# A recommendation tower on one core: middle tables looked up by groups of rows, between the units of the matmuls

## The chip, the cores and the metric

The kernel runs on one core of a Trainium2 chip. The time is the device time of one execution in microseconds; the lower, the better. The engines of a core work side by side, each through its own instructions in order, and wait for each other by semaphores: TensorE (PE, with weight loads shown apart as PEld), VectorE (DVE), ScalarE (ACT), GpSimd (POOL) and SyncE (SP, which here only issues DMAs).

## The reference

A batch of 2048 rows holds 32 ids each and 16 dense numbers. Each id picks one row of 64 floats from a table of its own. Three tables have 125000 rows (large), eight have 12500 (middle), and 21 have 1000 or 1250 (small).

```python
e = jnp.stack([tbl_0[ids[:, 0]], ..., tbl_31[ids[:, 31]]], axis=1)   # 2048 x 32 x 64
s = jnp.sum(e, axis=-1)                      # 2048 x 32
z = s[:, ROW] * s[:, COL]                    # all 496 pairs of fields
h = jnp.concatenate([z, dense_ctx], axis=1)  # 2048 x 512
h = jnp.maximum(h @ W_top1 + b_top1, 0.0)    # 512 -> 512
h = jnp.maximum(h @ W_top2 + b_top2, 0.0)    # 512 -> 256
y = h @ W_top3                               # 256 -> 1
```

Only the sum of an embedding row is used, so a table can be reduced to one number per row before anything is looked up.

## The kernel before

The batch lies as 16 tiles of 128 rows; four tiles are a group (512 rows), four groups are the batch. All of it stays on one core, in float32 where it counts.

Each field is reached in one of three ways. **Large** tables are gathered: GpSimd issues one indirect DMA for each field and tile (`gather`, 128 rows of 64 floats), and VectorE sums the rows (`big_rows`). **Small** tables are loaded whole (four chunks of 1.6 MB), summed row by row by VectorE into `sums`, split into three bf16 parts (`split_small`), and looked up by matmuls. An id is written as 20 or 16 times a high digit, plus a low digit. TensorE computes squared distances between digits and all possible digits (`small_dist`, into the banks `psD`), ScalarE turns them into indicators that are 1 at the right digit and 0 elsewhere (`indicator`): "hots" for the high digit, masks for the low one. `small_pick` multiplies hots by the parts, which gives for each batch row all sums with its high digit, and `small_take` on VectorE multiplies these by the mask and adds them up. **Middle** tables go the same way, one table after the other, each over the whole batch: SyncE loads one half of every row into one of four slots, GpSimd adds the other half into it by a DMA that accumulates (`add_half_rows`), and VectorE sums and splits (`mid_sums`). Then `mid_dist` makes four hots and four masks, `mid_pick` does four picks of 48 matmuls in all, and `mid_take` four products and one sum.

The digits themselves and their squares come from VectorE at the start (`features`), are transposed on TensorE into `featAT` and `featBT`, and feed the distances.

The 512 columns of `h` are ordered so that the first 256 (`early`) need only small fields and two large ones, and the last 256 (`late`) the rest. **Phase 1** computes layer 1 over the early columns: 16 units (4 groups by 4 blocks of 128 outputs, `layer1`), each of two float32 matmuls, stored in `h1part`. The middle lookups of the first tables are threaded between these units, those of the others follow behind. **Phase 2** does for each group four units of layer 1 over the late columns (`late_z` makes them, `transposes` turns them, `add_half` adds the early part, ScalarE does the relu), two units of layer 2 (`layer2`) and layer 3 (`layer3`, 8 matmuls of one column). It can start only when all eight middle tables are looked up for the first group, which is when the last table's picks have begun.

The order on every engine is the order in which the code is written. What releases a step is a count on a semaphore: `picked` and `taken` for lookups, `zE_ready`, `zL_body` and `zL_ready` for columns of `h`, `h_done` for units of the layers, `mid_summed` for tables.

Lines that come up below: L306 gather, L316 accumulating DMA, L531 to L540 `mid_sums`, L548 and L556 middle products and sums, L518 to L524 `small_take`, L573 `big_rows`, L642 `add_half`, L615 the largest product of `late_body`, L759 `mid_pick`, L777 transposes, L800 layer 1, L809 layer 2, L820 layer 3, L649 sums of the small tables, L472 the first digit step.

## Time and profile before

| | us |
|---|---|
| median of 3 runs | 251.84 (247.21, 251.84, 255.24) |
| the profiled execution's own time | 247.21 |
| its span, first to last instruction | 245.4 |
| PE, DVE, ACT, POOL busy | 186.3, 135.2, 99.5, 59.1 |
| mean granted TensorE clock | 0.867 of 2.4 GHz |

The execution's own time holds 1.8 us beside the span. The busy times are of the whole span and don't add up, since the engines work side by side. The profiled execution is the fastest of the three.

### The profile page before, as it was taken

What the parts mean: (1) busy time and instruction counts of PE and PEld (TensorE: products, weight loads), DVE (VectorE), ACT (ScalarE), POOL (GpSimd) and SP (SyncE); (2) the same over time, 40 slices, a digit from 0 to 9 for tenths busy, and PEclk for the clock granted to TensorE, in tenths of its full rate; (3) what the DMA queues carried; (4) which work ended last, traced back from release to release, by engine and by line L of the source; (5) the groups of instructions that cost most, each with busy time, mean ns of one, the idle gap of its engine ahead of it and who ended that gap; (6) DMA issues with size and microseconds to landing.
All of it is one profiled execution on the core that took longest, in us unless ns stands there. A gap on an engine that the chain in (4) does not pass through costs nothing.

```text
span 245.4 us, 3631 instructions
## 1 busy us (share of the span) xinstructions
PE 186.3 (76%) x1484; PEld 109.2 (45%) x1484; DVE 135.2 (55%) x227; ACT 99.5 (41%) x188; POOL 59.1 (24%) x64
## 2 busy tenths in 40 slices
PE   0394549985999507796995459647699999999995
PEld 0142014763585204544454436526545645645543
DVE  1899910675079518292939799797963130240310
...
GB/s 191 402 409 393 382 405 311 300 215 81 0 5 101 247 325 151 313 239 301 269 253 310 180 172 3 0 1 3 0 0 1 0 0 3 0 0 0 0 3 1
DMA packets 6977, 36.63 MB, mean 149 GB/s; under 512 B 1904, under 2 KB 2032, under 8 KB 5296
## 3 DMA queue, kind: packets, MB, share of 16 engines
q0 software_dynamic: 3712, 14.42, 28.4%
...
q10 hardware_dynamic: 224, 0.69, 1.0%
...
HBM read 36.38 MB, written 0.01 MB: 148 GB/s over the span
## 4 chain that ended last, share of the span: by engine, by line
PE 62%; DVE 20%; issue 6%; POOL 5%; DMA 3%; ACT 2%; another core or an unknown queue 1%; SPq 0%; DVEq 0%; ACTq 0%
PE psH L800 21%; PE psH L809 11%; PE psD L715 7%; DVE msums L531 6%; PE psL L759 6%; PE psL L745 5%; POOL rows L306 4%; DVE prods L548 4%; DVE s L556 4%; PE psL L820 3%; PE psZ L777 3%; DMA q_sb<-in_qconst 2%; PE psH L698 2%; PE psD L726 1%; DVE s L573 1%
## 5 line engine op out<-in xcount | busy, mean ns | idle before, releaser
L800 PE MATMUL psH<-zT,w_sb 128*128 128x512 f32 x128 | 63.3, 630 | 0.4 <-ACT zT L393 0.4
L306 POOL DMA_INDIRECT rows<-in_big,ids_sb x48 | 47.5, 990 | 18.8 <-issue 14.3
L759 PE MATMUL psL<-mparts,hotm 128*128 128x98 bf16 x384 | 24.7, 230 | 21.4 <-DVE prods L548 21.4
L800 PEld LDWEIGHTS psH<-zT,w_sb 128*128 128x128 f32 x128 | 24.9, 202 | 24.6 <-issue 22.7
L759 PEld LDWEIGHTS psL<-mparts,hotm 128*128 128x128 bf16 x384 | 22.4, 111 | 24.0 <-DVE prods L548 23.0
L642 DVE TENSOR_TENSOR lot<-psH,lot 128x512 f32<-128x512 f32 x16 | 11.1, 692 | 36.5 <-PE psH L800 36.5
L809 PE MATMUL psH<-lot,w_sb 128*128 128x512 f32 x64 | 28.6, 592 | 0.0
L715 PE MATMUL psD<-featAT,hotc_sb 96*128 96x512 bf16 x44 | 20.5, 537 | 10.5 <-issue 9.1
L531 DVE TENSOR_REDUCE msums<-slots 128x98 f32<-128x3136 f32 x8 | 27.3, 3418 | 0.2
L548 DVE TENSOR_TENSOR prods<-psL,maskm 128x392 f32<-128x392 f32 x32 | 17.4, 563 | 17.6 <-PE psL L759 15.2
L364 ACT ACTIVATE maskm<-psD 128x392 bf16<-128x392 f32 x32 | 13.8, 500 | 28.0 <-PE psD L731 27.1
L316 POOL DMA_DIRECT2D slots<-in_mid x8 | 10.5, 1309 | 58.5 <-PE psL L745 37.3
L518 DVE TENSOR_TENSOR prods<-psL,masks 128x376 f32<-128x376 f32 x16 | 8.6, 548 | 24.3 <-PE psL L745 24.2
L364 ACT ACTIVATE hotm<-psD 128x512 bf16<-128x512 f32 x32 | 17.0, 607 | 12.3 <-DVE prods L548 7.2
L426 ACT ACTIVATE lot<-lot 128x512 f32<-128x512 f32 x16 | 10.1, 629 | 26.0 <-DVE lot L642 26.0
L777 PE MATMUL psZ<-ident,area 128*128 128x128 f32 x48 | 8.8, 313 | 12.7 <-DVE area L585 11.9
L809 PEld LDWEIGHTS psH<-lot,w_sb 128*128 128x128 f32 x64 | 11.9, 190 | 13.9 <-issue 13.2
L393 ACT ACTIVATE zT<-psZ 128x512 f32<-128x512 f32 x12 | 7.1, 593 | 22.3 <-PE psZ L777 22.3
L400 ACT ACTIVATE lot<-psH,b_sb 128x512 f32<-128x512 f32 x16 | 11.0, 687 | 12.4 <-PE psH L800 12.3
L364 ACT ACTIVATE area<-psD 128x512 bf16<-128x512 f32 x22 | 11.9, 612 | 6.8 <-PE psD L715 4.1
L777 PEld LDWEIGHTS psZ<-ident,area 128*128 128x128 f32 x48 | 6.5, 160 | 18.1 <-DVE area L585 11.2
L715 PEld LDWEIGHTS psD<-featAT,hotc_sb 96*128 96x128 bf16 x44 | 4.0, 104 | 21.5 <-issue 16.4
...
## 6 DMA issues: line engine op xcount, KB each, us to landing
...
```

Source lines behind the costliest of these rows:

```text
L306: pool.indirect_dma_start(out=rows[:, f, t, :], out_offset=None, in_=big[f], in_offset=bass.IndirectOffsetOnAxis(ap=ids_sb[:, t, NSTREAM + ...
L364: act.activation(dst, src, ACT.Relu, bias=1.0, scale=-1.0).then_inc(hot_done, 1)
L400: act.activation(h1part[:, u, m, :], psH[:, (MT1 * u + m) % 2, :], ACT.Identity, bias=b1_sb[:, m:m + 1]).then_inc(part_copied, 1)
L531: v.reduce_sum(ms, slots[:, k % NSLOT, :].rearrange("p (r d) -> p r d", d=DH), axis=AX.X).then_inc(mid_summed, 1)
L548: v.tensor_tensor(prodm[:, tt, :], psL[:, n % 2, 0:GT * QM].rearrange("p (t q) -> p t q", t=GT), maskm[:, k % 2, tt, :], ALU.mult).then_in ...
L642: v.tensor_tensor(h1T[:, g % 2, m, :], psH[:, n % 2, :], h1part[:, g, m, :], ALU.add).then_inc(h1_added, 1)
L715: t_.matmul(o, hotc_sb[:, i * P:(i + 1) * P], featAT[:, g * GB:(g + 1) * GB], start=True, stop=True).then_inc(dist_done, 1)
L745: last = t_.matmul(psL[:, n % 2, c0:c1], hots[g][:, k, t * P:(t + 1) * P], parts[:, i, c0:c1], start=(i == 0), stop=(i == 2))
L759: last = t_.matmul(psL[:, n % 2, t * QM:(t + 1) * QM], hotm[:, k % 2, c:c + P], mparts[:, k % 2, i, :], start=(i == 0), stop=(i == 2))
L777: last = t_.transpose(z_bank(u, c)[:, t * P:(t + 1) * P], z[:, t, c * P:(c + 1) * P], ident[:, :])
L800: last = t_.matmul(psH[:, n % 2, :], w1_sb[:, k0 + c, m * P:(m + 1) * P], zT[:, u % 2, c, :], start=(c == 0), stop=(c == KE - 1))
L809: last = t_.matmul(psH[:, n % 2, :], w2_sb[:, c, m * P:(m + 1) * P], h1T[:, g % 2, c, :], start=(c == 0), stop=(c == MT1 - 1))
```

## The change

**Which tables are loaded.** Five middle tables are loaded (`NMID = 5`), the other three are gathered like the large ones, so six fields are gathered in 96 DMAs where there were 48. Two of the six are needed for the early columns, four for the late ones (`rows_last`). Gathers go in fours (`four`: one field, one group), each four behind a wait for a count of the other engines. Two of the five tables are still loaded by halves with an accumulating DMA; three are loaded in two plain pieces of 49 rows each, and VectorE sums each piece as soon as it's there. There are five slots.

**Lookups by groups.** A middle lookup is now of one table and one group: one hot (`mid_dist`), one pick of 12 matmuls (`mid_pick`) and one take (`mid_take`). There are 20: the five of group 0 between the last units of phase 1, the five of group g+1 between the units of group g in phase 2. There are no masks for them: the take is four instructions on VectorE, one for each tile, that compare a row of numbers (`iota`) with the low digit (`lom`), multiply by the pick and add up, with the sum as a second output (`accum_out`).

**The rest.** The parts of a split are no longer copied: the upper half of each float32 word is read as bf16 (`upper`), so a split is two subtractions. All 16 small picks come ahead of phase 1, with a ring of four banks, two of them the banks of the layers (`psH`), so layer 1 waits for the last small take. The early columns are made for groups 0, 1, 2, 3 apart. Layer 2 is turned: `h1T` is the stationary side and the weights move, 16 matmuls of 256 columns for a group in place of 8 of 512, and its result has the batch on the partitions. Layer 3 is done on VectorE (`outputs`: one addition of the bias for two tiles, then one instruction for each tile with relu, product and sum); its bias and weights are loaded once the slots are free. The squares of the digits of the last 12 tiles are made on GpSimd, three instructions for each of the two digits.

```diff
+
+NMID = 5
+NFIRST = 2
+HOT_RING = 10
+ADDED = (0, 1)
+NSLOT = 5
+SLOTS_OF = ((0,), (1,), (2, 3), (4, 2), (3, 0))
...
+GATHERED = LARGE + MIDDLE[NMID:]
+NSMALL, NBIG = len(SMALL), len(GATHERED)
 NSTREAM = NSMALL + NMID
-ORDER = SMALL + LARGE + MIDDLE
+ORDER = SMALL + GATHERED[:NFIRST] + MIDDLE[:NMID] + GATHERED[NFIRST:]
 BIG0 = NSMALL
-MID0 = NSMALL + NBIG
-assert (NSMALL, NBIG, NMID) == (21, 3, 8)
...
+        def upper(x):
+            return x.bitcast(BF16).rearrange("p (c h) -> p c h", h=2)[:, :, 1]
+        parts = [upper(wide[:, :]), upper(wrest[:, :]), wlast[:, :]]
+        mparts = [[upper(msums[:, r, :]), upper(mrest[:, r, :]), mlast[:, r, :]] for r in range(NMID)]
...
+            def mid_half(k, i):
+                sp.dma_start(slots[:, SLOTS_OF[k][i], :], mids[k][:, i, :]).then_inc(d_mid[k][i], 16)
+            places = [(k, i) for k in range(NMID) for i in range(len(SLOTS_OF[k]))]
+            for n, (k, i) in enumerate(places):
+                if n == NSLOT - 1:
                     sp.wait_ge(featT_done, len(FEAT_BANKS))
-                if k >= NSLOT:
-                    sp.wait_ge(mid_summed, k - NSLOT + 1)
-                sp.dma_start(slots[:, k % NSLOT, :], mids[k][:, 0, :]).then_inc(d_half[k % NSLOT], 16)
-                if k == 0:
-                    sp.dma_start(dense_sb[:, :, :], dense).then_inc(d_dense, 16)
-                    sp.dma_start(b1_sb[:, :], b1).then_inc(d_vec, 16)
-                    sp.dma_start(b2_sb[:, :], b2).then_inc(d_vec, 16)
-                    sp.dma_start(w3_sb[:, :], w3).then_inc(d_vec, 16)
+                if n >= NSLOT:
+                    sp.wait_ge(mid_summed, n - NSLOT + 1)
+                if k not in ADDED:
+                    mid_half(k, i)
+                if n == 3:
                     sp.dma_start(w1_sb[:, :, :], w1).then_inc(d_w1, 16)
-                if k == NSLOT:
                     sp.dma_start(w2_sb[:, :, :], w2).then_inc(d_w2, 16)
-            sp.wait_ge(y_copied, 1)
+            sp.wait_ge(mid_summed, PIECES)
+            sp.dma_start(b2_sb, b2).then_inc(d_last, 16)
+            sp.dma_start(w3_sb, w3).then_inc(d_last, 16)
...
+            def four(f, g):
+                for t in range(g * GT, (g + 1) * GT):
                     gather(f, t)
-            for t in range(TILES // 2, TILES // 2 + GT):
-                gather(0, t)
-            add_half_rows(0)
-            add_half_rows(1)
-
+            four(0, 0)
+            t0, nt = FEAT_BATCHES[1]
+            steps = 0
+            for ft, digits in ((featA, high_ready), (featB, low_ready)):
+                x, x1, x2 = (ft[:, t0:t0 + nt, i * NSTREAM:(i + 1) * NSTREAM] for i in range(3))
+                sq = squares[:, t0:t0 + nt, :]
+                pool.wait_ge(digits, 1)
+                if steps:
+                    pool.wait_ge(feat_ready, 3)
+                nc.gpsimd.tensor_tensor(sq, x, x, ALU.mult).then_inc(pool_chain, 1)
+                pool.wait_ge(pool_chain, steps + 1)
+                nc.gpsimd.tensor_copy(x1, sq).then_inc(pool_chain, 1)
...
+            pool.wait_ge(dist_done, 24)
+            four(0, 1)
+            pool.wait_ge(dist_done, 33)
+            four(1, 1)
...
             pool.wait_ge(picked, SMALL_PICKS)
-            add_half_rows(2)
-            for t in range(TILES // 2 + GT, TILES):
...
-            for k in range(6, NMID):
-                add_half_rows(k)
+            step = 0
+            for g in range(GROUPS):
+                if g == 1:
+                    pool.wait_ge(zE_ready, 2)
+                if g == 2:
+                    pool.wait_ge(mid_summed, PIECES)
+                    step = l1_done(GROUPS - 1) + 1
+                for f in range(NFIRST, NBIG):
+                    if step:
+                        pool.wait_ge(h_done, step if g >= 2 else min(step, l1_done(GROUPS - 1)))
+                    four(f, g)
+                    step += 2 if g == 0 else 1 + (f - NFIRST) % 2
 
...
+            def mid_sum(k, i):
+                r = slots[:, SLOTS_OF[k][i], :]
+                if k in ADDED:
+                    dve.wait_ge(d_added[k], 16)
+                    v.reduce_sum(msums[:, k, :], r.rearrange("p (r d) -> p r d", d=DH), axis=AX.X).then_inc(mid_summed, 1)
+                else:
+                    dve.wait_ge(d_mid[k][i], 16)
+                    v.reduce_sum(msums[:, k, i * QM // 2:(i + 1) * QM // 2], r.rearrange("p (r d) -> p r d", d=D),
+                                 axis=AX.X).then_inc(mid_summed, 1)
+            def mid_parts(k):
+                dve.wait_ge(mid_summed, SUMMED_AFTER[k])
+                link(v.tensor_tensor(mrest[:, k, :], msums[:, k, :], mparts[k][0], ALU.subtract))
+                v.tensor_tensor(mlast[:, k, :], mrest[:, k, :], mparts[k][1], ALU.subtract).then_inc(mparts_ready, 1)
...
+            def mid_take(j):
+                g, k = divmod(j, NMID)
+                n = SMALL_PICKS + j
...
-            def mid_take(k):
...
+                dve.wait_ge(taken, n - 1)
+                for t in range(GT):
+                    tile = g * GT + t
+                    last = v.scalar_tensor_tensor(out=unread[:, n % 2, t, :], in0=iota, scalar=lom[:, tile, k:k + 1],
+                                                  in1=psL[:, n % 2, t * QM:(t + 1) * QM],
+                                                  op0=ALU.is_equal, op1=ALU.mult,
+                                                  accum_out=s[:, tile, MID0 + k:MID0 + k + 1])
+                last.then_inc(taken, 1)
...
                 tt = slice(g * GT, (g + 1) * GT)
-                by_one(zL[:, :, L_31:EARLY], tt, 0, 31, 31).then_inc(zL_ready, 1)
+                for f in range(NFIRST, NBIG):
+                    dve.wait_ge(d_big[f][g], 16 * GT)
...
+                    return
+                v.tensor_tensor(h2[:, m, :, :], psH[:, n % 2, :].rearrange("p (t j) -> p t j", t=2),
+                                b2_sb.unsqueeze(1).to_broadcast([P, 2, H2]), ALU.add).then_inc(h2_ready, 1)
+                dve.wait_ge(h2_ready, u + 1)
+                for t in (0, 1):
+                    tile = g * GT + 2 * m + t
+                    v.scalar_tensor_tensor(out=h2[:, m, t, :], in0=h2[:, m, t, :], scalar=0.0, in1=w3_sb,
+                                           op0=ALU.max, op1=ALU.mult,
+                                           accum_out=y_sb[:, tile:tile + 1]).then_inc(y_made, 1)
...
             small_take(0)
+            mid_sum(2, 0)
             small_take(1)
+            mid_sum(2, 1)
+            small_take(2)
             dve.wait_ge(d_dense, 16)
-            early_small(first)
-            big_rows(0, 0, 2)
-            big_rows(1, 0, 2)
-            early_big(first)
-            small_take(2)
+            early_small(slice(0, GT))
+            early_group(0)
             small_take(3)
+            early_small(slice(GT, 2 * GT))
...
+            mid_parts(2)
             early_small(second)
-            mid_sums(0)
-            big_rows(0, 2, 4)
-            big_rows(1, 2, 4)
-            early_big(second)
-            mid_sums(1)
+            mid_sum(0, 0)
+            mid_parts(0)
+            mid_sum(1, 0)
+            mid_parts(1)
+            early_group(2)
+            mid_sum(3, 0)
+            early_group(3)
+            mid_sum(3, 1)
+            mid_parts(3)
             mid_take(0)
-            for k in range(2, NMID):
-                mid_sums(k)
-                mid_take(k - 1)
-                if k == NMID - 2:
-                    big_rows(2, 0, 4)
-            late_body(0)
-            last_take()
+            mid_take(1)
+            mid_sum(4, 0)
+            mid_take(2)
+            mid_take(3)
+            mid_sum(4, 1)
+            mid_parts(4)
+            mid_take(4)
...
+                    if g + 1 < GROUPS:
+                        for k in TAKES_BESIDE[m]:
+                            mid_take((g + 1) * NMID + k)
+                if g + 1 < GROUPS:
+                    late_z(g + 1)
+                outputs(g, 0)
+                outputs(g, 1)
...
+            def layer2(g, m, t0, t1):
                 n = l1_done(GROUPS + g) + m
-                h_bank_free(n)
-                for c in range(MT1):
...
-            def layer3(g):
-                if g == 0:
-
-                    pe.wait_ge(taken, mid_picks(NMID))
-                pe.wait_ge(h2_ready, MT2 * (g + 1))
-                for t in range(GT):
-                    for c in range(MT2):
...
+                for t in range(t0, t1):
+                    for c in range(MT1):
+                        pe.wait_ge(h1_ready, h1_pieces(g, c, m))
+                        b = (2 * m + t) * P
+                        last = t_.matmul(out_bank(g, m, t), h1T[:, g % 2, c, b:b + P],
+                                         w2_sb[:, c, :], start=(c == 0), stop=(c == MT1 - 1))
...
-            for n_p in range(2 * GT + 2):
+            for n_p in range(SMALL_PICKS):
                 small_pick(*divmod(n_p, GT))
-                for n_d in (AHEAD + 2 * n_p, AHEAD + 2 * n_p + 1):
+                for n_d in range(AHEAD + 2 * n_p, min(AHEAD + 2 * n_p + 2, SMALL_HOTS)):
...
-                    for k, i in mid_hots_beside(g, m):
-                        mid_dist(k, i)
+                    for j in hots_beside(g, m):
+                        mid_dist(j)
...
+                    for j in first_picks(g, m):
+                        mid_pick(j)
...
                 for m in range(MT1):
                     layer1(GROUPS + g, m)
-                    if m == 0 and g >= 1:
-                        layer3(g - 1)
-                layer2(g, 0)
+                    if g + 1 < GROUPS:
+                        for k in TAKES_BESIDE[m]:
+                            mid_pick((g + 1) * NMID + k)
+                    for j in late_hot(g, m):
+                        mid_dist(j)
+                layer2(g, 0, 0, 2)
+                for j in late_hot(g, MT1):
+                    mid_dist(j)
                 if g + 1 < GROUPS:
-                    for c in range(KE):
-                        transposes(GROUPS + g + 1, c)
-                layer2(g, 1)
-            layer3(GROUPS - 1)
+                    transposes(GROUPS + g + 1, 0)
+                layer2(g, 1, 0, 1)
+                if g + 1 < GROUPS:
+                    transposes(GROUPS + g + 1, 1)
+                layer2(g, 1, 1, 2)
```

TensorE in phase 2, one group. The rows of the kernel before are the first group: layer 1 (L800), layer 2 (L809), the transposes of the next group (L777) and, behind the next group's first unit, layer 3 (L820).

```order
L800 MATMUL psH<-zT,w_sb 128x512 x8
L809 MATMUL psH<-lot,w_sb 128x512 x4
L777 MATMUL psZ<-ident,area 128x128 x4
L777 MATMUL psD<-ident,area 128x128 x4
L809 MATMUL psH<-lot,w_sb 128x512 x4
L800 MATMUL psH<-zT,w_sb 128x512 x2
L820 MATMUL psL<-w_sb,slots 128x1 x8
```

The same place in the changed kernel, from the last unit of layer 1 of the second group on (L926). L860 is a hot of a middle table, L939 layer 2 turned, L901 the transposes.

```order
L860 MATMUL psD<-featAT,hotc_sb 128x512
L939 MATMUL psH<-w_sb,lot 128x256 x8
L860 MATMUL psD<-featAT,hotc_sb 128x512
L901 MATMUL psZ<-ident,area 128x128 x4
L939 MATMUL psH<-w_sb,lot 128x256 x4
L901 MATMUL psZ<-ident,area 128x128 x4
L939 MATMUL psH<-w_sb,lot 128x256 x4
L926 MATMUL psH<-mask_z,w_sb 128x512 x2
```

Layer 3 is gone from TensorE, hots (and, between the units of layer 1, picks) have come in, and the second transposes have moved behind half of a unit of layer 2.

VectorE from the small takes to the first late columns. Before, the small takes (L518 to L524) of two groups stand together, then the early columns:

```order
L518 TENSOR_TENSOR prods<-psL,masks 128x376 x4
L522 TENSOR_REDUCE s<-prods 128x4x10
L524 TENSOR_REDUCE s<-prods 128x4x11
L518 TENSOR_TENSOR prods<-psL,masks 128x376 x4
L522 TENSOR_REDUCE s<-prods 128x4x10
L524 TENSOR_REDUCE s<-prods 128x4x11
L596 COPY area<-dense_sb 128x8x16
```

In the changed kernel (L608 to L614 the takes, L625 the sum of one piece of a table):

```order
L608 TENSOR_TENSOR prods<-psL,mask_z 128x376 x2
L608 TENSOR_TENSOR prods<-psH,mask_z 128x376 x2
L612 TENSOR_REDUCE s<-prods 128x4x10
L614 TENSOR_REDUCE s<-prods 128x4x11
L625 TENSOR_REDUCE msums<-slots 128x49
L608 TENSOR_TENSOR prods<-psL,mask_z 128x376 x2
L608 TENSOR_TENSOR prods<-psH,mask_z 128x376 x2
```

Between the takes stands a piece of a middle table, which was summed behind all of them.

VectorE in phase 2 of the changed kernel, one group (L736 the addition of the early part, L641 the takes, L663 to L707 the next group's late columns, L762 and L767 the outputs), where before only four additions and the late columns stood:

```order
L736 TENSOR_TENSOR lot<-psH,lot 128x512
L641 SCALAR_TENSOR_TENSOR unread,s<-q_sb,lom,psL 128x98 x8
L736 TENSOR_TENSOR lot<-psH,lot 128x512
L641 SCALAR_TENSOR_TENSOR unread,s<-q_sb,lom,psL 128x98 x4
L736 TENSOR_TENSOR lot<-psH,lot 128x512
L641 SCALAR_TENSOR_TENSOR unread,s<-q_sb,lom,psL 128x98 x4
L736 TENSOR_TENSOR lot<-psH,lot 128x256 x2
L641 SCALAR_TENSOR_TENSOR unread,s<-q_sb,lom,psL 128x98 x4
L663 TENSOR_TENSOR area<-s 128x4x13
L698 TENSOR_TENSOR area<-s 128x4x115
L707 TENSOR_REDUCE s<-prods 128x4x4
```

Twenty takes' instructions and, behind the late columns, six of the outputs have come to VectorE in each of the first three groups.

## Rows read from the trace of the kernel before

**Rows 1.** The page: span, instructions, and busy time of each engine.

```profile
span 245.4 us, 3631 instructions
...
PE 186.3 (76%) x1484; PEld 109.2 (45%) x1484; DVE 135.2 (55%) x227; ACT 99.5 (41%) x188; POOL 59.1 (24%) x64
```

**Rows 2.** Stretches of the span: busy time by engine, granted clock (PEclk), DMA share, GB/s.

```profile
60.00:62.00 2.00, 2.00 (x7) 1.52 (x8) 0.00 (x0) 0.98 (x3) 0.00 (x0) 0.50 0.00 0
...
80.00:90.00 10.00, 3.42 (x16) 1.30 (x14) 3.93 (x6) 2.99 (x6) 7.55 (x8) 0.89 1.02 308
160.00:170.00 10.00, 5.18 (x60) 4.08 (x61) 8.60 (x11) 2.73 (x7) 0.00 (x0) 0.81 0.00 1
190.00:200.00 10.00, 10.00 (x37) 5.45 (x36) 2.70 (x9) 1.95 (x3) 0.00 (x0) 1.00 0.00 1
```

**Rows 3.** The chain that ended last: start us, us, what.

```profile
18.19 2.67 PE psH L698 x12
...
40.34 0.97 PE psL L745 x33
...
90.03 2.39 DMA rows<-in_big,ids_sb
...
117.07 0.70 PE psL L759 x12
117.77 0.44 PE psD L726 x2
...
162.38 3.43 DVE msums L531
...
176.72 0.60 ACT zT L393
177.46 7.11 PE psH L800 x16
184.57 3.43 PE psH L809 x8
188.00 0.44 PE psZ L777 x4
...
194.03 1.68 PE psL L820 x16
...
241.40 1.96 PE psL L820 x16
```

**Rows 4.** VectorE in order of time, to 58 us: start us, us, what.

```profile
15.03 13.39 DVE L649 TENSOR_REDUCE sums<-lot 128x49 f32<-128x3136 f32 x4
...
46.40 0.99 DVE L522 TENSOR_REDUCE s<-prods 128x40 f32<-128x800 f32 x1
...
48.22 1.00 DVE L518 TENSOR_TENSOR prods<-psL,masks 128x376 f32<-128x376 f32 x2
...
53.51 0.23 DVE L596 COPY area<-dense_sb 128x128 f32<-128x128 f32 x1
...
55.97 1.41 DVE L573 TENSOR_REDUCE s<-rows 128x8 f32<-128x512 f32 x2
```

**Rows 5.** Groups of instructions: busy us, mean ns of one, idle before and what ended it.

```profile
L531 DVE TENSOR_REDUCE msums<-slots 128x98 f32<-128x3136 f32 x8 | 27.3, 3418 | 0.2
...
L642 DVE TENSOR_TENSOR lot<-psH,lot 128x512 f32<-128x512 f32 x16 | 11.1, 692 | 36.5 <-PE psH L800 36.5
...
L540 DVE TENSOR_TENSOR mparts<-rest,mparts 128x98 bf16<-128x98 f32 x8 | 2.1, 261 | 0.3
```

**Rows 6.** Single shapes on VectorE and GpSimd: busy us, mean ns of one.

```profile
L472 DVE SCALAR_TENSOR_TENSOR slots<-ids_sb,q_sb 128x348 f32<-128x348 int32 x1 | 0.5, 514 | 0.0
...
L472 DVE SCALAR_TENSOR_TENSOR slots<-ids_sb,q_sb 128x116 f32<-128x116 int32 x1 | 0.3, 279 | 5.0 <-DMA q_sb<-in_qconst 5.0
```

**Rows 7.** GpSimd in order of time: start us, us, what.

```profile
1.58 0.28 POOL L300 TENSOR_SCALAR_AFFINE_SELECT ident<-ident 128x128 f32<-128x128 f32 x1
...
27.47 0.94 POOL L306 DMA_INDIRECT rows<-in_big,ids_sb  x1 [0.30 <-issue]
```

479 lines of the change are left out of this document (236 added, 243 removed).

## The prediction

> **What bounds the kernel now.** I read the page first for the shares [rows 1], then the stretches, then the chain. TensorE looks like the bound by its share, 186.3 of 245.4 us, but the stretches say otherwise. From 190 us on it is busy all the time at full clock; from 80 to 90 us it works 3.42 of 10 us, and from 160 to 170 us 5.18, with VectorE at 8.60 [rows 2]. The chain says why: at 90.03 it goes through gathered rows, which the third group's early columns wait for while GpSimd issues DMAs one by one; at 162.38 it goes through the sum of a middle table [rows 3]. So the kernel has a first part that VectorE and the gathers set, until 177.46 us, and phase 2, which TensorE alone sets, about 66 us. The reader is to see that phase 2 waits for all eight tables over the whole batch, although its first group needs only a quarter of the lookups.
>
> **The first part, up to 46.4 us.** Digits, 36 indicators and the first four small picks stand in the same order. The first pick starts at 40.34 [rows 3] behind TensorE's and ScalarE's work, while VectorE has the small tables summed at 28.4 [rows 4] and only their split to do. What the change saves there (three long digit steps fewer for each digit, a shorter split) is hidden by this idle time: 0. GpSimd's squares start behind four gathers, near 11.5 us. No row shows such an instruction: the nearest GpSimd row is 0.28 us for 128 elements [rows 7], so 312 elements are 0.3 to 0.7 us; a gather's 0.94 us is the other end. Six are 2 to 6 us, done by 14 to 18 us, and the last transposes that need them run at 18.19 us [rows 3]. I take 0, and up to 4 us for the range. The GPSIMD Engine Reference of the Trainium skill (§3.1) puts a two-input GpSimd instruction at 2.6 cycles per element and at twice VectorE's time; an estimate by it is 0.7 us and some dispatch for each of the four, which also hides.
>
> **VectorE from 46.4 us to phase 2.** From here the change makes VectorE one long list, and nothing else can be late for long. Its members, with durations:
> - four times the two sums behind small products, 46.40 to 48.22: 1.82 each, 7.3
> - 12 more small products, 0.50 each [rows 4]: 6.0
> - eight sums of 3136 elements (two tables by halves, three in two pieces), 3.42 each [rows 5]: 27.4. Before it was eight as well: three tables leave, three are summed in two pieces of the same size. Four of them are now ahead of group 2's columns.
> - early columns of small fields: 53.51 to 55.97 for eight tiles [rows 4], 2.5; two more for four tiles, 1.5 each by the elements: 5.5
> - two gathered fields and the last early columns for four tiles, 1.2 (a sum of eight tiles is 0.70 [rows 4], of four 0.43): 4.8 for four groups
> - five splits of two subtractions at 0.26 [rows 5], with their links 0.55: 2.8
> - five takes of four instructions. An instruction over 98 elements is 0.26 [rows 5], which is the lower end. The second output has no row. The upper end is 0.6, as if it cost another instruction and a wait. I take 0.36, near the lower end since it is the same number of elements and the sum leaves no second pass over them: 1.45 a take, 7.3
> - group 0's late columns: 0.9 for the two products (460 elements and 52, at 1.04 ns an element and 0.16 each, the slope and the rest of the sums' rows), 1.2 for 1024 gathered elements (800 take 0.99 [rows 4]), 1.5 for eight narrow products: 3.7
>
> Sum 64.8. It waits for TensorE three times: the picks 0 and 1 stand behind the third group's units (some 1.5 each), and pick 4 needs the last split (0.8): 3.9. So the late columns are ready at 46.4 + 64.8 + 3.9 = 115.1 us. TensorE has units of phase 1 for 16 x 1.72 = 27.5 us, starting near 67.4, where the list has its last small product, which frees the banks, and 5 picks, so it is never the last. The gathers are early enough: fours take 5 us (1.25 each [rows 7]), those for groups 2 and 3 are issued by 67 us and needed at 83 and 88, so the wait that [rows 2] show from 80 to 90 us is gone.
>
> Transposes (0.44) and the copy (0.60) [rows 3] with 0.2 of signalling: the second half of the first unit starts at 116.3, its first half is done by then, so phase 2 starts in effect at 115.5, in place of 177.46: 62 us earlier.
>
> **Phase 2, TensorE.** A unit of layer 1 is 1.72 (half of layer 2 is twice the matmuls and 3.43; four units by their own row are 7.11, 1.78 each with the start); transposes are 0.44 [rows 3]. Turned, layer 2 moves 256 columns 16 times in place of 512 columns 8 times: the same columns, 6.86 for a group. Twice the weight loads: layer 3 of before, 16 loads with one column each, takes 1.68, 0.105 each [rows 3], under the 0.213 that 256 columns take, so they hide: 0. A pick is 0.70, a hot 0.22 [rows 3].
> - groups 0 and 1: 6.88 + 6.86 + 0.88 + 5 x 0.70 + 5 x 0.22 = 19.2
> - group 2 (no hots): 18.1; group 3 (no picks, no transposes): 13.7
>
> Sum 70.2, against 65.9 before (layer 3, 4 x 1.68, is gone; 15 picks have come). VectorE in such a group: additions 3 x 0.69 + 2 x 0.42 = 2.9, takes 7.3, late columns 3.7, outputs 2 x (0.69 + 2 x 0.5) = 3.4, together 17.3 of 19.2. I followed one group in order: the add is due at 1.7, takes 0 and 1 end at 5.4, pick 2 (which needs take 0's bank) runs at 5.1, the third unit at 6.0, the last at 8.6 to 10.4; take 4 ends at 12.8, the late columns at 16.4; the transposes ask for the first of them at 15.0 and the rest at 17.1; the outputs are done at 20.9, just as the next group's first unit ends. No stall, with 0.7 to 1.5 us in hand.
>
> After the stall at the end of phase 1 the clock is at half, 1.2 GHz, for a few us, as at 60 us, where the granted clock is 0.50 [rows 2]: 1.0. Behind the last matmul: an addition of 256 columns, one instruction of relu, product and sum, 0.4 to 0.5 each, then the same 2.0 us from there to the end of the span (243.36 to 245.4 [rows 3]) less ScalarE's copy: 2.9.
>
> Sum: 115.5 + 70.2 + 1.0 + 2.9 = 189.6 span, and 1.8 around it: **191.4** against the profiled 247.21. The median of the three runs is 1.9% above that execution; I take half of that as lasting: **194**.
>
> **A rule against it.** The final instruction of layer 3 has two float32 sources in SBUF and a running sum. The trace has such an instruction without the sum: 348 elements 0.514, 116 elements 0.279, so 1.0 ns an element, one a cycle [rows 6]. The Vector Engine (DVE) Microarchitecture Reference of the Trainium skill (§7) says that this form with two non-bf16 SBUF sources halves throughput, for want of a port for the accumulator; the row agrees only for the form without a sum, where nothing is halved. By the rule 256 elements are 0.69 in place of 0.42, 1.1 us more in each group of VectorE and 0.3 at the end: 194.3, with the margin in phase 2 nearly gone.
>
> **Rivals.**
> - *VectorE becomes the bound of phase 2* (0.2). For it: 17.3 of 19.2 us is thin, and the sum as a second output is unmeasured. At 0.6 an instruction a take is 2.4: 4.8 more before phase 2, and 22.1 a group against 19.2, 19.2 and 18.1, 9.7 more. 194 + 14.5 = 208. Against it: the gain per element of these instructions is small and they don't depend on each other.
> - *Picks slower by the step of two* (0.1). The moving parts are now every second bf16 value. If 98 columns took twice as long, 15 picks cost 0.7 more each, half of which phase 2 shows on top of VectorE's slack: 200 to 204.
> - *The early chain is late* (0.1). Squares at 0.94 each, or a first chunk that lands late among the loads: 4 us, 198.
> - *The cheap ends* (0.07). Takes at 0.26 each, no loss of clock: 1.8 + 1.0 less, 189 to 191; with the fastest execution's level, 186.
> - *Slower than before* (0.03): the gathers. 96 of them, and the last 32 can start only after the tables are summed, 1.7 us into phase 2; they must land before group 3's late columns, 53 us in. That decides from (53 - 2) / 32 = 1.55 us for a gather; the row has 0.94 and a gap of 0.30, 1.25 [rows 7]. From 3.4 us each phase 2 grows by 58 us and the kernel is slower than before, near 252. Against it: those gathers meet no table loads, and even under full load [rows 2] the rows stay near 1.25.
> - *The units don't wait less*: if the order didn't do what it says, phase 2 would start near 177 again; the order of the changed kernel rules it out.
>
> **How the numbers follow.** The forecast has 0.5, with its own range 188 to 199. The range that holds 8 in 10 reaches down to 185, into the cheap ends and the fast runs, and up to 208, to the rival of VectorE. Every case but one is faster by far more than 2%, about what a measurement of this kernel can tell from no change: faster 0.96, same 0.01, slower 0.03.
>
> **What the profile would show.** Right: first unit over late columns near 115 us, VectorE over 9.5 of 10 us from 60 to 115, TensorE over 9.5 from there on at full clock, eight table sums done by 109, takes' instructions near 0.3 us. Wrong: waits of TensorE on takes or late columns in phase 2 (first rival), picks over 0.8 us at full clock (second), the first pick behind 42 us (third), VectorE waiting for gathered rows in late columns (the slow one). What would make it wrong beyond these is a wait that the order hides: a bank or a slot that comes free later than I followed.

## The result, and the profile after

The changed kernel takes **221.5 us** (median of 12 runs, 218.96 to 225.76) against 247.35 for the kernel before (12 runs): ratio 0.892, 95% interval 0.888 to 0.896. Six of the 12 executions, the profiled one among them, were over 1.5% above the fastest, and the ratio leaves such executions of either kernel out. The forecast was 194, range 185 to 208. The direction was right, the size wrong: 27 us of the expected gain are missing.

The page of the changed kernel (profiled execution 222.39 us), with the chain's shares by engine:

```profile
span 220.4 us, 3248 instructions
...
PE 162.7 (74%) x1200; PEld 97.8 (44%) x1200; DVE 131.0 (59%) x381; ACT 75.2 (34%) x139; POOL 99.7 (45%) x112
...
PE 48%; another core or an unknown queue 18%; issue 13%; ACT 11%; DVE 8%; ACTq 0%; DVEq 0%
```

A kernel on one core has no other core to wait for: 18% of the chain, some 40 us, are waits whose releaser the profile does not find. VectorE in order of time shows where (in square brackets the idle time before, and what ended it, with "remote" for another core or an unknown queue; L608 is a product behind a small pick, L641 a take, L736 the addition that opens a group of phase 2):

```profile
36.70 1.01 DVE L608 TENSOR_TENSOR prods<-psL,mask_z 128x376 f32<-128x376 f32 x2 [9.03 <-remote]
...
105.06 0.32 DVE L641 SCALAR_TENSOR_TENSOR unread<-q_sb,lom,psL 128x98 bf16<-128x98 f32 x1 [9.56 <-remote]
...
118.59 0.32 DVE L641 SCALAR_TENSOR_TENSOR unread<-q_sb,lom,psL 128x98 bf16<-128x98 f32 x1 [12.49 <-remote]
...
136.94 0.69 DVE L736 TENSOR_TENSOR lot<-psH,lot 128x512 f32<-128x512 f32 x1 [3.10 <-PE psH L926]
...
162.89 0.69 DVE L736 TENSOR_TENSOR lot<-psH,lot 128x512 f32<-128x512 f32 x1 [0.28 <-PE psH L926]
...
188.02 0.69 DVE L736 TENSOR_TENSOR lot<-psH,lot 128x512 f32<-128x512 f32 x1 [0.28 <-PE psH L926]
...
205.62 0.69 DVE L736 TENSOR_TENSOR lot<-psH,lot 128x512 f32<-128x512 f32 x1 [0.28 <-PE psH L926]
```

Six of the eight table sums and their splits are over at 95.5; by the terms of the forecast this place was due at 92.8 (115.1 less its late columns, takes, last two sums, last split and waits). Then two takes wait 9.56 and 12.49 us. Groups 0 and 1 of phase 2 take 26.0 and 25.1 us from addition to addition, group 2 takes 17.6. All engines from 102 us on show what a "remote" wait looks like:

```profile
102.13 0.20 PE L887 MATMUL psL<-mlast,hotm 128*128 128x98 bf16 x1
...
102.40 1.88 PE L926 MATMUL psH<-mask_z,w_sb 128*128 128x512 f32 x4
...
104.11 0.60 PE L901 MATMUL psZ<-ident,area 128*128 128x128 f32 x4
...
104.63 0.95 POOL L382 DMA_INDIRECT prods<-in_big,ids_sb  x1 [0.30 <-issue]
...
105.79 0.60 ACT L465 ACTIVATE hotm<-psD 128x512 bf16<-128x512 f32 x1 [3.21 <-remote]
...
110.03 0.69 ACT L499 ACTIVATE lot<-psH,b_sb 128x512 f32<-128x512 f32 x1 [3.65 <-remote]
...
114.63 0.95 POOL L382 DMA_INDIRECT prods<-in_big,ids_sb  x1 [0.30 <-issue]
115.73 0.60 ACT L492 ACTIVATE mask_z<-psZ 128x512 f32<-128x512 f32 x1 [5.01 <-remote]
...
116.38 2.07 PE L926 MATMUL psH<-mask_z,w_sb 128*128 128x512 f32 x2 [10.21 <-ACT mask_z L492]
```

The records have the pick for take 0 done at 102.3, the unit at 104.3, the transposes at 104.7 and the pick for take 1 at 105.2. Their users start at 105.06, 110.03, 115.73 and 118.59: TensorE's signals arrive one by one, 2.7 to 13.4 us late, while GpSimd issues gathers without a pause. The last of them comes 3.0 us after the last gather of this row ended (115.58). ScalarE's signal at 116.33 is taken by TensorE at once, at 116.38. The lateness builds up along a row of gathers: this one starts at 95.88, and ScalarE still copied units within 0.1 us of their end at 97.53, 99.47 and 101.41, beside its first five. Away from these waits, stretches and durations are near the forecast, and answer to [rows 2, 5] (stretches, then groups):

```profile
80.00:90.00 10.00, 10.00 (x31) 4.56 (x29) 9.79 (x11) 5.18 (x9) 7.56 (x9) 1.00 0.56 187
...
190.00:200.00 10.00, 10.00 (x68) 6.91 (x67) 8.29 (x44) 2.01 (x5) 0.00 (x0) 1.00 0.01 2
```

```profile
L625 DVE TENSOR_REDUCE msums<-slots 128x49 f32<-128x3136 f32 x6 | 20.5, 3416 | 0.1
L641 DVE SCALAR_TENSOR_TENSOR unread<-q_sb,lom,psL 128x98 bf16<-128x98 f32 x80 | 20.2, 312 | 32.8 <-remote 31.2 <-PE psL L887 1.6
...
L767 DVE SCALAR_TENSOR_TENSOR slots<-slots 128x256 f32<-128x256 f32 x14 | 5.4, 422 | 0.2
```

Of 32.8 us that VectorE waited ahead of takes, 31.2 have no known releaser.

### The profile page after: what moved, and what is told of

It is laid out like the page before. It is cut to its first block, busy times and chain, and to the rows that moved or that the text cites. A ratio compares the mean times of both kernels' runs of the same rounds, so it can differ in the third digit from the quotient of the medians.

```text
span 220.4 us, 3248 instructions
## 1 busy us (share of the span) xinstructions
PE 162.7 (74%) x1200; PEld 97.8 (44%) x1200; DVE 131.0 (59%) x381; ACT 75.2 (34%) x139; POOL 99.7 (45%) x112
## 4 chain that ended last, share of the span: by engine, by line
PE 48%; another core or an unknown queue 18%; issue 13%; ACT 11%; DVE 8%; ACTq 0%; DVEq 0%
PE psH L926 21%; PE psH L939 11%; PE psL L887 4%; PE psD L850 3%; ACT area L465 3%; PE psZ L901 3%; DVE prods L608 2%; ACT lot L499 2%; ACT mask_z L492 2%; DVE unread L641 1%; PE psL L873 1%; DVE s L614 1%; PE psD L860 1%; ACT hotm L465 1%
## 5 line engine op out<-in xcount | busy, mean ns | idle before, releaser
L926 PE MATMUL psH<-mask_z,w_sb 128*128 128x512 f32 x128 | 66.5, 645 | 15.6 <-ACT mask_z L492 15.6
L382 POOL DMA_INDIRECT slots<-in_big,ids_sb x32 | 30.5, 952 | 40.6 <-PE psH L926 25.8
L382 POOL DMA_INDIRECT rows<-in_big,ids_sb x32 | 31.0, 969 | 31.1 <-PE psH L873 14.5
L926 PEld LDWEIGHTS psH<-mask_z,w_sb 128*128 128x128 f32 x128 | 24.9, 205 | 38.3 <-ACT mask_z L492 19.1
L641 DVE SCALAR_TENSOR_TENSOR unread<-q_sb,lom,psL 128x98 bf16<-128x98 f32 x80 | 20.2, 312 | 32.8 <-remote 31.2
L939 PE MATMUL psH<-w_sb,lot 128*128 128x256 f32 x120 | 30.8, 408 | 3.9 <-ACT lot L524 1.9
L939 PEld LDWEIGHTS psH<-w_sb,lot 128*128 128x128 f32 x120 | 23.8, 205 | 9.8 <-DVE lot L736 3.1
L499 ACT ACTIVATE lot<-psH,b_sb 128x512 f32<-128x512 f32 x16 | 11.0, 687 | 29.9 <-PE psH L926 18.4
L625 DVE TENSOR_REDUCE msums<-slots 128x49 f32<-128x3136 f32 x6 | 20.5, 3416 | 0.1
L524 ACT ACTIVATE lot<-lot 128x512 f32<-128x512 f32 (+1 forms) x20 | 10.5, 544 | 28.8 <-DVE lot L736 27.8
L736 DVE TENSOR_TENSOR lot<-psH,lot 128x512 f32<-128x512 f32 (+1 forms) x20 | 11.3, 582 | 13.3 <-PE psH L926 11.1
L382 POOL DMA_INDIRECT prods<-in_big,ids_sb x16 | 15.1, 946 | 7.7 <-issue 4.6
L465 ACT ACTIVATE hotm<-psD 128x512 bf16<-128x512 f32 x20 | 11.9, 593 | 19.2 <-remote 9.9
L382 POOL DMA_INDIRECT feat_rows<-in_big,ids_sb x16 | 15.3, 957 | 6.3 <-issue 4.6
L901 PE MATMUL psZ<-ident,area 128*128 128x128 f32 x64 | 10.7, 294 | 6.0 <-ACT mask_z L492 2.7
L901 PEld LDWEIGHTS psZ<-ident,area 128*128 128x128 f32 x64 | 8.3, 152 | 12.3 <-issue 7.8
L774 DVE TENSOR_REDUCE sums<-lot 128x49 f32<-128x3136 f32 x4 | 13.4, 3403 | 0.0
## 6 DMA issues: line engine op xcount, KB each, us to landing
lot<-in_small SPq DMA_DIRECT2D x4, 1568.0 KB, 13.7
```

The source lines that it names most:

```text
L382: pool.indirect_dma_start(out=rows[:, f, t, :] if f < NFIRST else rows_last[t // GT][:, f - NFIRST, t % GT, :], out_offset=None, in_=big[f ...
L465: act.activation(dst, src, ACT.Relu, bias=1.0, scale=-1.0).then_inc(hot_done, 1)
L499: act.activation(h1part[:, u, m, :], psH[:, (MT1 * u + m) % 2, :], ACT.Identity, bias=b1_sb[:, m:m + 1]).then_inc(part_copied, 1)
L625: v.reduce_sum(msums[:, k, i * QM // 2:(i + 1) * QM // 2], r.rearrange("p (r d) -> p r d", d=D), axis=AX.X).then_inc(mid_summed, 1)
L641: last = v.scalar_tensor_tensor(out=unread[:, n % 2, t, :], in0=iota, scalar=lom[:, tile, k:k + 1], in1=psL[:, n % 2, t * QM:(t + 1) * QM] ...
L774: v.reduce_sum(sums[:, rr], small_sb[:, rr, :], axis=AX.X).then_inc(small_summed, 1)
```

## The experiments

Eighteen kernels ran. Times are medians of 4 to 11 runs; beside them the kernel before took 247.1 to 249.8. In the first five rows of the table and in the two without any indirect transfer, the rows used are not the looked-up ones, so the output is not the reference's; all others compute the whole.

| kernel | us |
|---|---|
| no late gathers | 192.2 |
| late: plain transfers from SyncE | 192.9 |
| late: plain transfers from GpSimd | 190.3 |
| late: arithmetic on GpSimd | 197.8 |
| late gathers of 32 rows | 220.5 |
| GpSimd waits on other engines' signals | 229.7 |
| no indirect transfer at all | 194.6 |
| before, with waits on TensorE's units | 248.3 |
| before, no indirect transfer | 229.9 |
| one series; the same, takes last | 264.8; 264.5 |
| one series, break after each four: fill, plain transfer, arithmetic, until landed | 264.7, 248.4, 213.2, 204.9 |
| changed kernel, until landed | 206.6 |
| one series, landing waits after all fours but two; the same with an early gap | 201.1; 200.5 |

Pieces of the edits are shown; "..." stands for what is left out.

**Is it the gathers, and what of them?** First, the 64 late ones left out:

```
-                for f in range(NFIRST, NBIG):
-                    four(f, g)
```

> Left out: the 64 late gathers (four tables, 16 tiles each) and VectorE's waits for them; the values of those four tables are read from rows that are in SBUF already, so the output is not the reference's. Everything else as in the changed kernel. The trace of the changed kernel shows consumers of TensorE's semaphores released 2 to 12 us after the matmul ended, nearly all of them while GpSimd issues gathers. Theory A (GpSimd waits on TensorE's semaphores between its gathers, and this holds TensorE's signals back) and theory B (the gathers as such hold them back, whatever GpSimd waits for) both expect the late waits to go from 70 us on, the first unit of the late columns at 115 to 118 us instead of 134.9, groups of phase 2 at 17.6 to 19.2 us instead of 25 to 26, and 188 to 196 us. Theory C (the delays come from TensorE's own program: its instruction fetch, the order of picks and units) expects them to stay: 216 to 222 us.

Measured: 192.2 us (191.4 to 193.7), ratio to before 0.775 (0.768 to 0.781). The late gathers cost 29 us, and the changed order without them takes what the forecast said. Theory C falls: TensorE's program is the same, and takes 0 and 1 wait 2.68 and 1.86 us, for a known releaser.

```
-                        pool.wait_ge(h_done, step ...)
+                        unit_used(step ...)   # part_copied, h1_added or h2_ready
```

> All 96 gathers stay; each wait of GpSimd for a semaphore of TensorE is put on the semaphore that ScalarE or VectorE raises when they have used the same result (transposed digits copied, indicator made, pick taken, early part copied, sum added), so that the gathers are issued at nearly the same pace. Theory A: the delays go, 190 to 198 us, with the picks taken within 1 us of their end. Theory B: nothing changes, 216 to 224 us. Theory C: the same 216 to 224 us.

Measured: 229.7 us (224.6 to 230.2), so not faster; takes wait 13.96 and 13.19 us. Theory A falls. The time is above the 216 to 224 of theory B as well; why this version is slower than the changed kernel stays open.

```
-            pool: gather(f, t)
+            sp.dma_start(rows_last[g][:, f - NFIRST, t, :], big[f][t * P:(t + 1) * P, :])
```

> The 64 late gathers of GpSimd become 64 plain transfers of the same 128 rows of 64 bytes, issued by SyncE with the same waits on TensorE's semaphores; they read the first rows of each table and not the looked-up ones, so the output is not the reference's. Theory A, if any engine's waits between transfers do it: 212 to 222 us; if only GpSimd's: 190 to 198. Theory B, that it is GpSimd's work on indirect transfers: 190 to 198 us, no late waits after 70 us. If the small transfers as traffic do it (theory D): 212 to 222 us. Theory C: 216 to 222 us.

(A row is 64 numbers, so 256 bytes, not 64 as the expectation has it.) Measured: 192.9 us, ratio 0.779 (0.773 to 0.785). Theory D falls: neither the traffic nor the waits between the transfers do it. VectorE in this trace (L642 takes, L737 additions):

```profile
98.91 0.32 DVE L642 SCALAR_TENSOR_TENSOR unread<-q_sb,lom,psL 128x98 bf16<-128x98 f32 x1 [2.54 <-PE psL L888]
...
101.81 0.32 DVE L642 SCALAR_TENSOR_TENSOR unread<-q_sb,lom,psL 128x98 bf16<-128x98 f32 x1 [1.86 <-PE psL L888]
...
116.60 0.85 DVE L664 TENSOR_TENSOR area<-s 128x112 f32<-128x112 f32 x4
120.89 0.69 DVE L737 TENSOR_TENSOR lot<-psH,lot 128x512 f32<-128x512 f32 x1 [3.45 <-PE psH L927]
...
139.32 0.69 DVE L737 TENSOR_TENSOR lot<-psH,lot 128x512 f32<-128x512 f32 x1 [0.21 <-PE psH L927]
...
157.81 0.69 DVE L737 TENSOR_TENSOR lot<-psH,lot 128x512 f32<-128x512 f32 x1 [0.28 <-PE psH L927]
...
175.41 0.69 DVE L737 TENSOR_TENSOR lot<-psH,lot 128x512 f32<-128x512 f32 x1 [0.28 <-PE psH L927]
```

Takes 0 and 1 wait 2.54 and 1.86 us, for a known releaser; groups take 18.4, 18.5 and 17.6. Against it the changed kernel is 16.05 us late at its first addition (136.94), 23.6 at the second, 30.2 at the third and at the fourth: the loss ends with the last gather, at 186.6.

Then GpSimd's other work in their place, plain transfers from GpSimd, and shorter gathers:

```
+                        nc.gpsimd.tensor_tensor(busy[:, 1, :], busy[:, 0, :], busy[:, 0, :], ALU.mult)
```

> The changed kernel with each of the 64 late gathers of GpSimd replaced by one multiplication of 128x400 f32 numbers on GpSimd (an estimated 0.9 us from 0.72 us for 128x312 in the changed kernel's trace), with the same waits at the same places; the four tables' values are read from rows that are in SBUF already, so the output is not the reference's. Theory B1 (only GpSimd's work on indirect transfers holds TensorE's signals back): 190 to 195 us, as without the late gathers (192.2). Theory B2 (any long work of GpSimd does, or its waits beside it): 205 to 222 us, with takes and copies waiting 2 to 12 us behind TensorE as in the changed kernel.

Measured: 197.8 us (193.8 to 199.0). The takes have no late signals (they wait 2.41 and 1.86 us for a known releaser). B2 falls. The four executions spread over 5 us, and the fastest is near the run without late gathers, so no size is given for what the arithmetic costs; VectorE is busy 143.4 us in the profiled one against 130.7 without it, which is the likely source.

```
-                pool.indirect_dma_start(out=..., in_=big[f], in_offset=...)
+                pool.dma_start(rows_last[...], big[f][t * P:(t + 1) * P, :])
```

> The 64 late transfers are issued by GpSimd as in the changed kernel, with the same waits, but as plain transfers of 128 rows of 256 bytes (the first rows of each table, so the output is not the reference's) in place of indirect ones. The same plain transfers from SyncE took 192.9 us. Theory B1a (it is that GpSimd makes a transfer's descriptors, indirect or not): 212 to 224 us with the late waits of the changed kernel. Theory B1b (it is the reading of indices, which only the indirect form does): 190 to 198 us.

Measured: 190.3 us, ratio 0.773 (0.769 to 0.777). Takes 0 and 1 wait 3.72 and 1.86 us for a known releaser. The same bytes from the same engine do no harm (they take it 0.53 us each): only the indirect form does.

```
-                        ap=ids_sb[:, t, ...]
+                        ap=ids_sb[0:32, t, ...]
```

> The 64 late gathers fetch 32 rows each instead of 128, with the same waits; their values are not used (the four tables' values are read from other rows that are in SBUF), so the output is not the reference's. If the harm goes with the number of descriptors: GpSimd's time for one falls below 0.95 us and of the 29 us that the late gathers cost about a quarter stays, 196 to 203 us. If it goes with the number of instructions, whatever they fetch: 214 to 222 us.

Measured: 220.5 us, ratio 0.888 (0.879 to 0.898). GpSimd's time for one is 0.87 us against 0.95. The harm goes with the instructions, not with the rows. Its take 0 waits longer still:

```profile
113.97 0.32 DVE L648 SCALAR_TENSOR_TENSOR unread<-q_sb,lom,psL 128x98 bf16<-128x98 f32 x1 [17.86 <-remote]
```

**Did the kernel before pay too?**

```
             for t in range(TILES):
+                of_pe(t)              # h_done, 4 to 7
                 gather(2, t)
```

> The kernel before, with a wait of GpSimd on TensorE's unit semaphore put ahead of each four of its gathers of 75 to 116 us (4 to 7 units done, so the gathers are hardly later). Theory A: its chain around 90 to 117 us gets late waits of 2 to 10 us behind TensorE, 253 to 270 us. Theories B, C and D: within 2% of the kernel before, 244 to 251 us, since the number and place of its gathers are the same.

Measured: 248.3 us, ratio 0.997 (0.992 to 1.002). A second refutation of A.

```
-            for f in (0, 1): ... gather(f, t)
+            sp.dma_start(rows[:, f, t, :], big[f][t * P:(t + 1) * P, :])
```

> The kernel before with its 48 gathers turned into plain transfers of the same size from SyncE (first rows of each table, so the output is not the reference's). Theory B1 says that the kernel before paid as well: TensorE's gaps of 0.8 to 2.2 us without a releaser at 22 to 35 us go, its first product comes at about 31 us instead of 40.3, and the time falls to 225 to 238 us. Rival (the gathers cost only where picks follow each other in the changed order): 243 to 249 us, and then the kernel before could not have shown the price.

Measured: 229.9 us, ratio 0.934 (0.926 to 0.941): the kernel before paid 18 us for its gathers. TensorE from 20 us on, in that run:

```profile
20.75 5.16 PE L700 MATMUL psD<-featAT,hotc_sb 96*128 96x512 bf16 x11 [1.34 <-ACT masks L349]
...
31.38 1.15 PE L730 MATMUL psL<-parts,area 128*128 128x40 bf16 x33 [0.92 <-DVE parts L490]
```

Eleven indicators run in one piece and the first pick comes at 31.38, not at 40.34 [rows 3]. Between 22 and 35 us TensorE was busy 12.04 us here and 5.88 before. In the trace of the kernel before, TensorE, and then a piece of its chain:

```profile
33.54 0.61 PE L715 MATMUL psD<-featAT,hotc_sb 96*128 96x512 bf16 x1 [2.18 <-issue]
```

```profile
114.14 2.28 another core or an unknown queue
```

Part of the 18 us is presumably rows that are there in time (the wait at 90.03 [rows 3]) and table halves that a free GpSimd adds sooner, so this run doesn't price the signals alone.

```
-            four(0, 0) ... four(1, 3) ... four(f, g)
+            sp.dma_start(rows[:, f, t, :], big[f][t * P:(t + 1) * P, :])
```

> All 96 gathers, the first 32 too, become plain transfers of the same size from SyncE; they read the first rows of each table, so the output is not the reference's. The run with plain late transfers took 192.9 us, and its trace still has waits of 3.3 to 9.0 us of VectorE for small picks between 30 and 63 us, while GpSimd gathers. Theory B1 with a price in the first part too: these waits go, the first product comes at 30 to 32 us instead of 36.7, and the time is 182 to 188 us. Rival (the first part is bound by VectorE's sums and the loads of the tables, which cover it): 191 to 194 us.

Measured: 194.6 us, ratio 0.789 (0.783 to 0.795). The first product comes at 31.26 instead of 36.69, but VectorE then waits 18.10 us, until 55.38, for a piece of a table, which SyncE issued behind the 32 small transfers. The run can't price the first part.

**Is it the unbroken series?** The next two move the late gathers into one series of 64, 1.25 us apart. The waits for units go, and the rows of the last two groups lie in a slot that comes free earlier (the wait for the table sums is `mid_summed, 4` in place of `PIECES`):

```
-                    if step: pool.wait_ge(h_done, ...)
                     four(f, g)
```

and, in the second, the takes of the first group behind both halves of the last table:

```
-            mid_take(0), mid_take(1), mid_sum(4, 0), mid_take(2), mid_take(3), mid_sum(4, 1), ...
+            mid_sum(4, 0), mid_sum(4, 1), mid_parts(4), mid_take(0) ... mid_take(4)
```

> All 64 late gathers go in one series from the last small pick on (about 71 to 151 us), without waits for TensorE's units; the rows of the last two groups lie in the slot that the second middle table leaves early. Theory B1 with its price where TensorE's picks are waited for: the series passes 71 to 95 us, where VectorE works on its own list, and is done at 151 instead of 186.6 us, so the groups 1 and 2 of phase 2 lose less; but it runs through the takes of 96 to 120 us as now. 206 to 216 us. A rival (the price is one for each gather, wherever it stands): 217 to 224 us.

> As the run before, and VectorE's five takes of the first group behind both halves of the last table instead of between them, with TensorE's picks 2 to 4 behind the last unit of the first phase. Theory B1: VectorE's list needs nothing of TensorE until 103 us, picks 0 and 1 are long made by then, and three picks and the late columns stand beside gathers: 200 to 211 us, 3 to 8 us less than the run before. Rival (the late signals of picks 2 to 4 and of the first late units cost what the ones between the sums did): within 2 us of the run before.

Measured: 264.8 and 264.5 us, ratios 1.077 (1.070 to 1.084) and 1.076 (1.068 to 1.085): slower than the kernel before, and my expectation was 50 us off. The same 64 gathers now cost 72 us against plain transfers. The first of the two, all engines around a unit of phase 1, and VectorE's first take (L633):

```profile
88.28 3.78 PE L918 MATMUL psH<-mask_z,w_sb 128*128 128x512 f32 x4 [5.15 <-issue]
...
100.86 0.69 ACT L491 ACTIVATE lot<-psH,b_sb 128x512 f32<-128x512 f32 x1 [9.90 <-remote]
...
112.06 0.60 ACT L484 ACTIVATE mask_z<-psZ 128x512 f32<-128x512 f32 x1 [10.51 <-remote]
...
112.71 1.12 PE L893 MATMUL psZ<-ident,area 128*128 128x128 f32 x4 [20.65 <-issue]
...
171.21 0.32 DVE L633 SCALAR_TENSOR_TENSOR unread<-q_sb,lom,psL 128x98 bf16<-128x98 f32 x1 [75.14 <-PE psL L879]
```

The unit ends at 92.06, its copy starts 8.8 us later, and TensorE has nothing it may do for 20.65 us from that end on. Phase 1 drags on so far that take 0 starts at 171.21, 20 us after the last gather (151.0). So the pauses that the waits for units had made matter more than the place. Four runs put a break after each four gathers, each run one of these lines:

```
                     four(f, g)
+                    nc.gpsimd.memset(busy[:, :], 0.0)                  # short fill
+                    pool.wait_ge(d_big[f][g], 16 * GT)                 # until landed
+                    pool.dma_start(busy[:, ...], big[0][0:P, 0:16])    # plain transfer
+                    nc.gpsimd.tensor_tensor(busy[:, 1, :], ...)        # multiplication
```

> The version with one series of 64 gathers (264.8 us), with one small fill of GpSimd (128x64 numbers) after each four gathers. Theory S1 (an unbroken series of indirect transfers holds TensorE's signals; any other work of GpSimd lets them out): copies of units no longer wait 9 to 10 us, and the time falls to 200 to 222 us. Theory S2 (the signals pass only while GpSimd issues nothing for some microseconds): 255 to 266 us. Theory S3 (the rate of gathers alone counts): 255 to 266 us too.

> The same series, with GpSimd waiting after each four gathers until they have landed (an estimated 2 us: the kernel with SyncE's small constants shows 2.0 us from issue to landing at a quiet time). Theories S1 and S2: the signals are let out after each four, late by 5 us at most; the series ends at about 183 us and so the last groups' rows come late: 205 to 225 us. Theory S3: the rate is 0.7 of the series', a price of 0.7 of 75 us: 240 to 250 us.

> The same series, with one plain transfer of 128 rows of 64 bytes issued by GpSimd after each four gathers (0.53 us each in the run with plain transfers from GpSimd). Theory S1: 200 to 222 us. S2 and S3: 255 to 266 us. In the kernel before, plain transfers of a table half stood after 12, 6, 6 and 6 gathers in the stretch in which TensorE's signals were prompt.

> The same series, with one multiplication of 128x400 numbers on GpSimd (0.93 to 1.0 us) after each four gathers; the series then ends near 167 us. Theory S1: 200 to 222 us, near the run with the short fill. S2: 245 to 266 us. S3: the rate is 0.83 of the series', 250 to 256 us.

GpSimd in order of time: the short fill; the multiplication; waiting until landed.

```profile
76.85 0.17 POOL L436 MEMSET busy<- 128x64 f32 x1
77.30 1.16 POOL L382 DMA_INDIRECT feat_rows<-in_big,ids_sb  x1 [0.27 <-issue]
...
82.19 0.18 POOL L436 MEMSET busy<- 128x64 f32 x1
```

```profile
78.09 0.86 POOL L439 TENSOR_TENSOR busy<-busy 128x400 f32<-128x400 f32 x1
79.22 0.97 POOL L382 DMA_INDIRECT feat_rows<-in_big,ids_sb  x1 [0.27 <-POOL busy L439]
...
83.97 0.87 POOL L439 TENSOR_TENSOR busy<-busy 128x400 f32<-128x400 f32 x1
```

```profile
101.08 0.95 POOL L381 DMA_INDIRECT prods<-in_big,ids_sb  x1 [1.76 <-DMA feat_rows<-in_big,ids_sb]
...
107.54 0.95 POOL L381 DMA_INDIRECT prods<-in_big,ids_sb  x1 [1.77 <-DMA prods<-in_big,ids_sb]
```

The gap runs from the end of a four's last gather to the start of the next one's first.

| between fours | gap, us | a four every, us | time, us |
|---|---|---|---|
| nothing | 0.30 | 5.0 | 264.8 |
| fill, 0.17 | 0.44 | 5.15 | 264.7 |
| plain transfer, 0.60 | 0.89 | 5.63 | 248.4 |
| multiplication, 0.87 | 1.15 | 5.89 | 213.2 |
| nothing, until landed | 1.76 | 6.46 | 204.9 |

Theory S1 (any other work lets them out) falls with the fill. S2 (only a stretch in which GpSimd issues nothing) falls with the multiplication. S3 in its linear form falls too: 15% fewer gathers per us (one four per 5.89 us in place of 5.0) take away 52 of 72 us. What fits is a pause without an indirect transfer that must be long enough: a gap of 0.44 us gives nothing back, 0.89 gives 16 us, 1.15 gives 52 and 1.76 gives 60. That its length alone decides is not shown: the gaps are also filled with different work, and pause and rate are one variable here.

**The same line in the changed kernel, and versions beyond it:**

```
                     four(f, g)
+                    pool.wait_ge(d_big[f][g], 16 * GT)
```

> The changed kernel with one line more: after each late four GpSimd waits until its rows have landed, a gap of 1.75 us by the run with such waits (204.9 us). If an unbroken series is what made the changed kernel lose its 29 us: 198 to 208 us, the last of a unit's signals late by 5 us at most, and the first late unit near 118 us instead of 134.9. If the series in the changed kernel, already broken by its waits for units, is not improved by it: 218 to 226 us.

Measured: **206.6 us** (204.9 to 208.9), ratio to before 0.841 (0.822 to 0.859). The takes start at 99.99 and 101.91, the first late unit's addition comes at 121.56 instead of 136.94. What it still costs is 13.7 us over plain transfers, and most of that is a new wait, for the rows themselves, since the gathers are slower now:

```profile
153.93 1.22 DVE L708 TENSOR_REDUCE s<-slots 128x16 f32<-128x1024 f32 x1 [3.01 <-DMA slots<-in_big,ids_sb]
...
179.39 1.22 DVE L708 TENSOR_REDUCE s<-slots 128x16 f32<-128x1024 f32 x1 [7.65 <-DMA slots<-in_big,ids_sb]
```

```
+                    if g or (f - NFIRST) % 2 == 0:
+                        pool.wait_ge(d_big[f][g], 16 * GT)
```

> The version with one series and landing waits (204.9 us), without the waits behind the second and fourth four of the first group, where VectorE needs nothing of TensorE (71 to 95 us). The run with these waits had its last rows at about 180 us and waited 9.4 us of ScalarE for them; the series now ends 4 to 7 us earlier: 197 to 202 us, if TensorE's units of the first phase have slack for eight gathers in a row. If they have not, 204 to 209 us.

Measured: 201.1 us (198.5 to 202.9), ratio 0.810 (0.778 to 0.843). This is the series again, in place of the changed kernel's waits for units. The rows come in time, but eight gathers in a row (89.18 to 98.89) bring back a wait of 9.85 us ahead of take 0 (105.23), and the first addition is at 126.67.

```
-            pool.wait_ge(dist_done, 33)
-            four(1, 1)
             for k in ADDED:
                 add_half_rows(k)
+            pool.wait_ge(taken, 1)
+            four(1, 1)
```

> As the run before, and in the first part the eight gathers in a row of 25 to 35 us are broken: the table halves are added after four of them, and the other four wait for the first product. The first product comes at 31 to 33 us instead of 36.7. If the first part's signals are on the path: 2 to 5 us less than the run before, 193 to 199 us. If the loads or VectorE's list cover them (their rival in the run without any gathers, which gave no gain there): within 1.5 us of the run before.

Measured: **200.5 us** (199.95 to 200.9), ratio 0.812 (0.799 to 0.825); with the run before, from which it can't be told apart, the fastest that does the whole computation. The first product comes at 31.57 and not 36.44, as expected of the pause, yet take 0 starts at 105.35 against 105.23. The first part's late signals are covered by what comes behind them.

## Why the prediction was wrong, step by step

- **"It waits for TensorE three times ... 3.9"** is the step that failed: these three waits were 9.56, 12.49 and 0.90 us, together 22.95. The terms took TensorE's signals as prompt beside gathers. With plain transfers the waits are 2.54, 1.86 and 1.28 us.
- **"No stall, with 0.7 to 1.5 us in hand"** in phase 2: right for the work, wrong for the same reason. 18.4, 18.5 and 17.6 us without late gathers against the forecast's 19.2, 19.2, 18.1; groups 0 and 1 took 26.0 and 25.1 us beside them.
- **"The gathers are early enough"**: true of their rows. I priced gathers by GpSimd's time, by their landing and by the queue, and had no term for what they do to a third engine. The slower rival was about gathers, but by their pace, and it did not happen: they kept to 1.25 us.
- **The first part at 0**: I read 40.34 [rows 3] as TensorE's and ScalarE's work. It was partly the gathers' price: without them the kernel before reaches its pick at 31.38. The trace had the sign, gaps of TensorE of 0.8 to 2.2 us with no releaser, and one wait of 2.28 us on an unknown queue, at 114; I passed over both. But from 76.59 to 83.46 its copies followed units at once beside the first six gathers of a row of twelve, so even a careful reader had evidence on both sides. Beside the other six TensorE had no work whose lateness could show.
- **VectorE's list**: late columns ready at 115.1 forecast, 117.45 with plain transfers (116.60 + 0.85). Errors offset each other in it. The two sums that the list starts from came at 43.39 and not at 46.40, and the takes were cheaper; but behind three of the small picks VectorE waited 3.99, 1.46 and 1.58 us, which the list had at nothing, and was busy 45.51 of 55 us from 60 to 115, not over 9.5 of 10. Sums 3.42 as said. **Takes**: 0.31 an instruction at a pace of 0.24, so 1.0 us a take, the cheap end and not 1.45.
- **Strided picks**: 12 matmuls in 0.54 us, one start every 0.045; those of the kernel before, without the step, start as close (24 in 1.22 us). Every second bf16 costs nothing here, and that rival is dead. The 0.16 us below the forecast's 0.70, five times a group, is what groups 0 and 1 are shorter by.
- **Squares on GpSimd**: hidden, 0, as said (0.44 to 0.76 each).
- **The rule against it**: the product with a running sum over 256 numbers took 0.42 us (0.422 in the row of L767), not 0.69. The rule of the Trainium skill (Vector Engine (DVE) Microarchitecture Reference, §7), that two non-bf16 SBUF sources halve this form's throughput, does not hold here.
- **VectorE as the bound**: no; with plain transfers TensorE is busy 38.00 of 38 us from 120 to 158.
- **The sum**: 194 against 192.9 and 192.2 for the kernel without its late indirect transfers. The mechanism of the change was right; the missing 27 us are one unpriced interaction. That the rest meets so closely is in part luck. The first addition of phase 2 was due at 117.2 (115.5 + 1.7) and came at 120.89 with plain transfers, and the three groups behind it were 2.0 us shorter in all. The last step was too large as well: half of 1.9% on 191.4 is 1.8, which gives 193.2 and not 194, and over 12 runs the kernel before took 247.35 against the 247.21 that I scaled from, so next to nothing of it was lasting.
